# Routed rows cut into 16 tiles of 256 and 7 tiles of 128 slots in place of 23 of 256

## The diff under test

The slots are now 39 blocks of 128: 16 tiles of 256 slots and 7 of 128 slots, 23 tiles still. They run in the order wide, wide, narrow, seven times, and then two wide ones. Each tile still loads both weight matrices. In layer 1 a narrow tile keeps the high and the low part of its 128 rows side by side as one operand of 256 columns, so that two matmuls (low weights and high weights, each by both parts) take the place of three; VectorE then adds the two halves of the result out of PSUM and ScalarE's gelu reads that sum. (The narrow product thus also holds the term low by low.) Layer 2 of a narrow tile is done for one half of rows in place of two. w1 is split in halves by output column rather than by input half, and TensorE waits for each half of w1 and of w2 by itself. The steps of tiles are all written out, where 16 of them were a loop of two. The routing in the setup stage works out more values: eight operations, one per expert, are replaced by a few over all experts at once, and small ones are added. The rest of the diff (row loads and stores, the transposes, row statistics and copies) only follows the widths and the order. The core:

```diff
     SLOTS = 256
     HALVES = SLOTS // P
-    TILES = (T * TOP + ME * (SLOTS - 1)) // SLOTS
+    BLOCKS = (T * TOP + ME * (P - 1)) // P
+    WIDE = 16
+    NARROW = BLOCKS - WIDE * HALVES
+    TILES = WIDE + NARROW
+    ZEROED = 21
...
-        mT_hi = sb("mT_hi", [P, KD * SLOTS], F32R, late)
-        mT_lo = sb("mT_lo", [P, KD * SLOTS], F32R, late)
+        mT = sb("mT", [P, 2 * KD * SLOTS], F32R, late)
...
+        mT_hi, mT_lo = mT[:, 0:KD * SLOTS], mT[:, KD * SLOTS:2 * KD * SLOTS]
+        mT4 = mT[:, 0:KD * SLOTS].rearrange("p (k t n) -> p k t n", k=KD, t=2)
...
-        def steps_of_tiles(eng, step):
-
-            last_pair = (TILES - 2) // 2 * 2
-            step(Graph(1, 0, 1))
-            second_pair(step)
-            pairs_of_graphs(eng, step, 4, last_pair)
-            for n in range(last_pair, TILES):
+        ORDER = []
+        for n in range(NARROW):
+            ORDER += [2 * n, 2 * n + 1, WIDE + n]
+        ORDER += [WIDE - 2, WIDE - 1]
+
+        def halves(j):
+
+            return HALVES if ORDER[j] < WIDE else 1
+
+        def uses(j, h):
+
+            return sum(1 for i in range(j) if halves(i) > h)
+
+        def narrow(j):
+
+            return sum(1 for i in range(j) if halves(i) == 1)
+
+        def rows_of(j):
+
+            at = ORDER[j] * SLOTS if halves(j) == HALVES else WIDE * SLOTS + (ORDER[j] - WIDE) * P
+            return slice(at, at + halves(j) * P)
+
+        def steps_of_tiles(step):
+
+            for n in range(1, TILES):
                 step(Graph(n, n // 2, n % 2))
...
             def high_w1(j):
                 act.wait_ge(sem("w1_in"), (j + 1) * 16)
-                for k in range(KD):
-                    nc.scalar.copy(m1h[:, k, :], wraw[:, k * F:(k + 1) * F]).then_inc(sem("w1_hi"), 1)
+                for c in range(2):
+                    f = slice(c * F // 2, (c + 1) * F // 2)
+                    nc.scalar.copy(m1h[:, :, f], w1raw[:, :, f]).then_inc(sem("w1_hi"), 1)
...
                 for q in range(KF // 2):
-                    act.wait_ge(sem("layer1_done"), j * 4 + (q + 1))
-                    wait_from(act, sem("h_split"), (j - 1) * 4 + (q + 1))
-                    nc.scalar.activation(h_hi[g.par][:, q * 512:(q + 1) * 512], bank[2 + q][:, :], ACT.Gelu)
-                    nc.scalar.activation(hf[q][:, :], bank[2 + q][:, :], ACT.Gelu).then_inc(sem("gelu"), 1)
+                    if halves(j) == HALVES:
+                        act.wait_ge(sem("layer1_done"), j * 4 + (q + 1))
+                        wait_from(act, sem("h_split"), (j - 1) * 4 + (q + 1))
+                        nc.scalar.activation(h_hi[g.par][:, q * 512:(q + 1) * 512], bank[2 + q][:, :], ACT.Gelu)
+                        nc.scalar.activation(hf[q][:, :], bank[2 + q][:, :], ACT.Gelu).then_inc(sem("gelu"), 1)
+                    else:
+                        act.wait_ge(sem("h_summed"), narrow(j) * 4 + (q + 1))
+                        nc.scalar.activation(h_hi[g.par][:, q * 256:(q + 1) * 256], hf[q][:, 0:256], ACT.Gelu)
+                        nc.scalar.activation(hf[q][:, 256:512], hf[q][:, 0:256], ACT.Gelu).then_inc(sem("gelu"), 1)
...
-            for e in range(ME):
-
-                step_done(nc.vector.scalar_tensor_tensor(
-                    out=sc3[0][:, e, :], in0=rk3[:, e, :], scalar=first_slot[:, e:e + 1], in1=oh3[:, e, :],
-                    op0=ALU.add, op1=ALU.mult))
-            dve.wait_ge(sem("routed"), count)
...
+            then_wait(nc.vector.tensor_tensor(sc3[0], rk3, for_all(2), ALU.is_ge))
+            step_done(nc.vector.tensor_tensor(own3[:, 1, :], own3[:, 1, :], own3[:, 0, :], ALU.subtract))
+            then_wait(nc.vector.tensor_tensor(sc3[1], sc3[0], for_all(0), ALU.mult))
+            step_done(nc.vector.tensor_tensor(own3[:, 1, :], own3[:, 1, :], wide_tile[:, :], ALU.mult))
+            then_wait(nc.vector.tensor_tensor(sc3[0], sc3[1], for_all(1), ALU.add))
+            step_done(nc.vector.tensor_tensor(texp_f[:, :], own3[:, 1, :], own3[:, 0, :], ALU.add))
+            then_wait(nc.vector.tensor_tensor(sc3[1], sc3[0], rk3, ALU.add))
             step_done(nc.vector.tensor_scalar(texp_i[:, :], texp_f[:, :], float(ME - 1), None, ALU.min))
-            dve.wait_ge(sem("routed"), step_done(nc.vector.tensor_scalar(
-                first_slot[:, :], base[:, :], float(SLOTS), None, ALU.mult)))
-            for e in range(ME):
-
-                step_done(nc.vector.scalar_tensor_tensor(
-                    out=sc3[0][:, e, :], in0=rk3[:, e, :], scalar=first_slot[:, e:e + 1], in1=oh3[:, e, :],
-                    op0=ALU.add, op1=ALU.mult))
-            dve.wait_ge(sem("routed"), count)
-            dve.wait_ge(sem("routed"), step_done(nc.vector.tensor_reduce(
-                slot_f[:, :], scan[0][:, :].rearrange("p (e g) -> p g e", e=ME), AX.X, ALU.add)))
+            then_wait(nc.vector.tensor_tensor(sc3[0], sc3[1], oh3, ALU.mult))
+            then_wait(nc.vector.tensor_reduce(
+                slot_f[:, :], scan[0][:, :].rearrange("p (e g) -> p g e", e=ME), AX.X, ALU.add))
...
             def low_rows(j):
                 dve.wait_ge(sem("m_hi"), j + 1)
-                nc.vector.tensor_tensor(mT_lo[:, :], bank[0][:, :], mT_hi[:, :].bitcast(F32),
-                                        ALU.subtract).then_inc(sem("m_split"), 1)
-
-            def low_w1(j, parts=range(KD)):
-                for k in parts:
-                    dve.wait_ge(sem("w1_hi"), j * 2 + (k + 1))
-                    nc.vector.tensor_tensor(m1l[:, k, :], wraw[:, k * F:(k + 1) * F],
-                                            m1h[:, k, :].bitcast(F32), ALU.subtract).then_inc(sem("w1_split"), 1)
+                if halves(j) == HALVES:
+                    low = nc.vector.tensor_tensor(mT_lo, bank[0][:, :], mT_hi.bitcast(F32), ALU.subtract)
+                else:
+                    low = nc.vector.tensor_tensor(mT4[:, :, 1, :], bank[0][:, 0:D].rearrange("p (k n) -> p k n", k=KD),
+                                                  mT4[:, :, 0, :].bitcast(F32), ALU.subtract)
+                low.then_inc(sem("m_split"), 1)
+
+            def sum_h(j):
+                for q in range(KF // 2):
+                    dve.wait_ge(sem("layer1_done"), j * 4 + (q + 1))
+                    wait_from(dve, sem("h_split"), (j - 1) * 4 + (q + 1))
+                    nc.vector.tensor_reduce(
+                        hf[q][:, 0:256].rearrange("p (m n) -> p m n", m=2),
+                        bank[2 + q][:, :].rearrange("p (m t n) -> p m n t", m=2, t=2), AX.X, ALU.add).then_inc(
+                        sem("h_summed"), 1)
+
+            def low_w1(j, parts=range(2)):
+                for c in parts:
+                    dve.wait_ge(sem("w1_hi"), j * 2 + (c + 1))
+                    f = slice(c * F // 2, (c + 1) * F // 2)
+                    nc.vector.tensor_tensor(m1l[:, :, f], w1raw[:, :, f], m1h[:, :, f].bitcast(F32),
+                                            ALU.subtract).then_inc(sem("w1_split"), 1)
 
             def low_w2(j, last_tile=False):
                 for q in range(2):
                     dve.wait_ge(sem("w2_hi"), j * 2 + (q + 1))
                     lo = W2_AT[last_tile] + HW + q * HW // 2
-                    last = nc.vector.tensor_tensor(msplit[:, lo:lo + HW // 2],
-                                                   wraw[:, HW + q * HW // 2:HW + (q + 1) * HW // 2],
-                                                   msplit[:, lo - HW:lo - HW // 2].bitcast(F32), ALU.subtract)
-                last.then_inc(sem("w2_split"), 1)
+                    nc.vector.tensor_tensor(msplit[:, lo:lo + HW // 2],
+                                            wraw[:, HW + q * HW // 2:HW + (q + 1) * HW // 2],
+                                            msplit[:, lo - HW:lo - HW // 2].bitcast(F32), ALU.subtract).then_inc(
+                        sem("w2_split"), 1)
 
             def tile_step(g):
                 low_w2(g.n - 1)
+                if halves(g.n) == 1:
+                    sum_h(g.n)
...
-            def layer1(j, parts=range(KF // 2)):
+            def layer1(j):
                 pe.wait_ge(sem("m_split"), j + 1)
-                pe.wait_ge(sem("w1_split"), (j + 1) * KD)
-                for q in parts:
+                for q in range(KF // 2):
+                    if q % 2 == 0:
+                        pe.wait_ge(sem("w1_split"), j * 2 + q // 2 + 1)
                     wait_from(pe, sem("gelu"), (j - 1) * 4 + (q + 1))
                     for m in (2 * q, 2 * q + 1):
+                        f = slice(m * P, (m + 1) * P)
+                        to = bank[2 + q][:, (m % 2) * SLOTS:(m % 2 + 1) * SLOTS]
                         for k in range(KD):
-                            f, s = slice(m * P, (m + 1) * P), slice(k * SLOTS, (k + 1) * SLOTS)
-                            last = split_product(nc.tensor, bank[2 + q][:, (m % 2) * SLOTS:(m % 2 + 1) * SLOTS],
-                                                 (m1h[:, k, f], m1l[:, k, f]), (mT_hi[:, s], mT_lo[:, s]),
```

(126 more changed lines are left out.)

66 lines of the change are left out of this document (33 added, 33 removed).

## The program it belongs to

```python
x = x + _L0_gnn_ref(_layernorm(x), adj, nodemask, Wqk, Wv)            # 64 graphs x 128 nodes x 256
x = x + _L0_ffn_ref(_layernorm(x), W_gate, b_gate, W_thr, b_thr, W_exp, b_exp)   # 8 dense experts
x = x + _L1_gnn_ref(_layernorm(x), adj, W1, b1, W2, b2, W3, b3)
x = x + _L1_ffn_ref(_layernorm(x), expert_weights, expert_indices, w1, w2)

def _L1_ffn_ref(x, expert_weights, expert_indices, w1, w2):   # 2048 rows of x are routed
    NUM_EXPERTS, TOP_K = 8, 2
    order = jnp.argsort(expert_indices.reshape(-1))           # 4096 assignments, sorted by expert
    bin_ids = expert_indices.reshape(-1)[order]
    token_ids = order // TOP_K
    xg = x_flat[token_ids]
    for e in range(NUM_EXPERTS):                              # w1[e]: 256 x 1024, w2[e]: 1024 x 256
        h = jax.nn.gelu(xg @ w1[e], approximate=False)
        y = jnp.where((bin_ids == e)[:, None], h @ w2[e], y)
    out = zeros.at[token_ids].add(expert_weights.reshape(-1)[order][:, None] * y)
```

## Where the time went without the edit

| what | value |
|---|---|
| median of 3 runs | 1169.27 us (1169.03 to 1171.54) |
| profiled execution, its own time | 1173.6 us |
| its span in the profile | 1171.5 us |
| TensorE busy, share of the span | 95% |
| VectorE, ScalarE, GpSimd busy | 77%, 49%, 54% |
| mean granted TensorE clock | 0.977 of full |

### One profiled run, no edit

The page is one execution under the profiler, slowest core; times in us unless marked ns, Lnnn a source line. Parts: engine busy times, 40 slices in busy tenths (PEclk is TensorE's granted clock), DMA queues, the critical chain, the costliest instruction groups (busy, mean ns, idle before and its releaser), DMA issues.

```text
span 1171.5 us, 28261 instructions
## 1 busy us (share of the span) xinstructions
PE 1112.0 (95%) x7123; PEld 983.1 (84%) x7123; DVE 897.7 (77%) x2586; ACT 571.6 (49%) x1569; POOL 630.5 (54%) x958
## 2 busy tenths in 40 slices
PE   3889995999999998999999999999999999999997
PEld 2666674788888888999999998888888888888886
DVE  6687774788888875777777774788888888888883
ACT  2666563243333447676776774333433343333332
POOL 3253331366666656677676773355555555555442
PEclk8999998999999998999999999999999999999997
DMA  6566655121122224666666762122222222222100
GB/s 167 168 193 213 217 172 177 36 71 65 67 69 74 92 68 162 200 214 221 218 194 220 222 201 86 48 65 72 65 78 69 74 65 67 74 65 78 56 20 21
DMA packets 129951, 137.83 MB, mean 118 GB/s; under 512 B 15772, under 2 KB 121720, under 8 KB 129912
## 3 DMA queue, kind: packets, MB, share of 16 engines
q1 hardware_dynamic: 126840, 128.99, 35.2%
q0 software_dynamic: 3072, 8.39, 2.1%
HBM read 98.02 MB, written 39.32 MB: 117 GB/s over the span
## 4 chain that ended last, share of the span: by engine, by line
PE 82%; DVE 7%; issue 5%; POOL 2%; ACT 2%; DMA 2%; SPq 1%; DVEq 0%; POOLq 0%; ACTq 0%
PE bank L89 22%; PE bank L90 21%; PE bank L91 21%; PE bank L1500 8%; PE bank L1515 2%; PE bank L1416 2%; DVE msplit L1307 1%; PE bank L1402 1%; PE bank L1445 1%; PE bank L1456 1%; DVE msplit L1300 1%; DMA xa<-in_x_dram 1%; POOL rstd L336 1%; DVE xn L343 1%; PE bank L1483 1%
## 5 line engine op out<-in xcount | busy, mean ns | idle before, releaser
L89 PE MATMUL bank<-wsplit,xT_lo 128*128 128x512 f32 x512 | 209.5, 409 | 1.6 <-ACT my L912 1.6
L90 PE MATMUL bank<-wsplit,xT_hi 128*128 128x512 f32 x512 | 203.6, 398 | 0.0
L91 PE MATMUL bank<-wsplit,xT_hi 128*128 128x512 f32 x512 | 202.6, 396 | 0.0
L681 POOL TENSOR_TENSOR h_lo<-hf,h_hi 128x512 fp32r<-128x512 f32 x92 | 158.3, 1747 | 35.9 <-ACT hf L907 35.7
L1202 DVE SCALAR_TENSOR_TENSOR even<-bank,gw,even 128x256 f32<-128x256 f32 x320 | 152.8, 478 | 28.1 <-PE bank L91 24.3
L600 POOL TENSOR_TENSOR aT_lo<-aT,aT_hi 128x256 fp32r<-128x256 f32 x126 | 93.8, 745 | 141.5 <-ACT aT L828 140.3
L823 ACT CAST aT_hi<-bank 128x256 fp32r<-128x256 f32 x190 | 71.1, 374 | 130.8 <-PE bank L1500 129.2
L333 POOL TENSOR_SCALAR veps<-mv 128x1 f32<-128x1 f32 x128 | 28.4, 222 | 172.9 <-DVE mv L327 165.5
L91 PEld LDWEIGHTS bank<-wsplit,xT_hi 128*128 128x128 f32 x512 | 96.8, 189 | 23.7
L89 PE MATMUL bank<-mT_hi,msplit 128*128 128x256 f32 x368 | 107.0, 291 | 6.8 <-issue 4.6
L89 PE MATMUL bank<-gnn_hi,aT_lo 128*128 128x256 f32 x384 | 109.7, 286 | 0.9 <-DVE aT_lo L1143 0.9
(11 more groups left out here) (195 smaller groups left out, 3240.8 us busy)
## 6 DMA issues: line engine op xcount, KB each, us to landing
wraw<-in_L_ffn_w_dram SPq DMA_DIRECT2D x46, 1024.0 KB, 5.3
kept<-st SPq DMA_DIRECT2D x64, 192.0 KB, 1.9
xa<-in_x_dram SPq DMA_DIRECT2D x64, 128.0 KB, 2.2
vin<-kept SPq DMA_DIRECT2D x64, 128.0 KB, 2.1
xin<-in_x_dram SPq DMA_DIRECT2D x64, 128.0 KB, 2.2
out_dram<-xo SPq DMA_DIRECT2D x64, 128.0 KB
routed_x<-zeros SPq DMA_DIRECT2D x23, 256.0 KB, 2.2
mx<-routed_x SPq DMA_DIRECT2D x23, 256.0 KB, 2.7
```

The lines of the kernel that those rows point to most:

```text
L89: pe.matmul(out, lhs_lo, rhs_hi, start=first, stop=False)
L90: pe.matmul(out, lhs_hi, rhs_lo, start=False, stop=False)
L91: return pe.matmul(out, lhs_hi, rhs_hi, start=False, stop=last)
L681: nc.gpsimd.tensor_tensor(h_lo[g.par][:, q * 512:(q + 1) * 512], hf[q][:, :], h_hi[g.par][:, q * 512:(q + 1) * 512].bitcast(F32), ALU.subt ...
```

## Timing with the edit

The kernel needs nearly the same time, 0.39% more.

The time went up from 1169.96 us to 1174.12 us (medians of 20 runs each): a ratio of 1.0039, 95% interval 1.0027 to 1.0052. The runs of the changed kernel also spread more, 1170.27 to 1180.58 us against 1167.98 to 1171.54 us.

What follows compares the result with a forecast made beforehand. The prediction took TensorE to bound the stage of tiles: 33.5 us of matmuls removed less 14 us of new waits, with routing about even, gave 19.5 us gained and 1150 us. The range was 1140 to 1163 us, with 0.88 for faster.

Steps and rivals of the forecast that it cites:

- TensorE's saving: Layers 1 and 2 of narrow tiles: 40 matmuls fewer at 0.12 us, 4.8 us each, at most 33.5 us for seven.
- TensorE bounds the stage: Stage of tiles: TensorE sets the pace, 11.95 us a tile, with 96 matmuls of about 0.12 us without a gap.
- 2 us of new waits for each narrow tile: Stage of tiles: new waits take back 2 us of each narrow tile's saving, 14 us in all.
- strongest way to the other side: VectorE's reductions delay splits and weight loads: 5.5 us waits against 4.8 saved per narrow tile, about 1174 us; slower given 0.08.
- The reductions: VectorE, before the next tile's rows and w1: four new per narrow tile, 0.7 to 1.0 us each, 3 to 4 us.
- splits of 2.35 us and of 2.94 us: Weight splits in the stage of tiles: lengths taken as 2.35 us for one split and 2.94 us for w1's.
- The w2 load: Stage of tiles: a weight load lands in 5.3 us, starting only after the split before it; cycle about 9 us.
- The routing: Setup stage: eight dependent operations of 4.61 us go, five wide ones and a dozen small ones come, about even.

## Review

### Why the prediction was wrong

**Main cause.** The narrow tiles took 4.8 us of matmuls each from TensorE, but not from the chain that set the time. Three tiles went round a ring of 37.5 us that holds no matmul: VectorE's w2 split, four reductions, ScalarE's gelu, the next w1's split, the row statistics, the next w2 split, and a 5.6 us load of w2 that can start only then. With the ring's three removable parts taken out together (a second raw w2 buffer, no reductions, GpSimd's subtraction cut to 16 columns) and the same matmuls, three tiles took 31.64 us and the kernel 1135.3 us, 0.9694 of the time before, against 1.0039 with the change as it is.

**TensorE's saving, 40 matmuls at 0.12 us per narrow tile, 33.5 us in all: right.** It gives 3 x 11.95 - 4.8 = 31.05 us for three tiles, and 31.64 was measured with the three parts taken out, 0.6 us more, which is about the time that TensorE still stood idle there (3.6 of 199 us, in 6.3 such rounds). The whole stage was then 33.4 us shorter than in the kernel before with GpSimd's subtraction cut (245.3 against 278.6 us).

**That TensorE bounds the stage: true by a hair only.** The pace was read from one of the first steps, 11.95 us, where nearly all later ones took 12.25 us. The prediction saw that TensorE waits up to 0.3 us for the w2 split and that this wait would grow, but not what stood behind it: in the loop the way from the transposes over ScalarE, VectorE's two splits and the row statistics to the start of layer 2 was 0.3 us longer than TensorE's own. With GpSimd's subtraction cut, the kernel before ran at 11.95 us a tile throughout and took 0.9916 of its time. A chain that ties with the bound has nothing to give when the bound gets shorter.

**The step that failed: "2 us of new waits for each narrow tile".** Three tiles took 37.5 us where 36.8 less 4.8 would have been the full saving, so the waits were 5.5 us a narrow tile, 38 us in all and not 14. The mechanism was the one named as the strongest way to the other side (VectorE's reductions delay the splits, and the splits the loads), with its 5.5 us and its 1174 us; it was given 8% for slower. That its time agrees to 0.1 us with the median is partly luck, since it had no term for GpSimd and none for the routing. What went wrong was to price each wait by its own cycle (9 us for one weight buffer) and not to follow the order of the engines round from one w2 split to the next over three tiles.

**The reductions, estimated at 3 to 4 us: 2.47 us measured for four** (680 ns each). Their own length was over-estimated and their effect under-estimated, since they also put VectorE between TensorE and gelu: ScalarE waited for them 33.8 us in seven tiles. Without them the kernel took 1155.6 us, 0.9846 of before, 1.9% less than with them.

**VectorE and GpSimd: missing from the sum.** The prediction took splits of 2.35 us and of 2.94 us from the first steps as they stood. In the loop of the kernel before each split already took 3.5 us beside GpSimd's subtraction, and in the changed kernel one w2 split in three took 4.54 us, just ahead of the load that nothing hides. The six splits of three tiles did not get longer in sum (20.9 us before, 17.9 after); what changed is that before TensorE's work covered all but 0.3 us of them a tile, and now they were part of what set the pace. With that subtraction cut (the low part of gelu's output left out), each half took 1222 ns, and the changed kernel 1151.0 us (0.9815), 2.2% less than it took with it: the largest of the three single effects.

**The w2 load: right in kind.** A second raw buffer alone gave 1163.3 us (0.9929), 1.1% less than without. The three single effects add up to 5.2%, the three together gave 3.4%: they are parts of one ring, and once it is shorter than TensorE's own 31 us, TensorE sets the pace. What was not run: a second raw buffer for w1, or another order of wide and narrow tiles.

**The rest of the change.** Written-out steps and finer splits with wide tiles only took 1167.3 us (0.9965), so they hide no loss. Against that the changed kernel takes 0.7% more, about 8.7 us, for the narrow tiles and the new routing together.

**The routing, called about even: wrong too.** The prediction counted eight operations of 4.61 us as work that goes. One of the eight took 3.44 us of that, because it stood beside a GpSimd subtraction of 3.42 us (19.45 against 19.43 us). In two other runs with the old routing (the kernel before with GpSimd's work cut in the stage of tiles, and the one with written-out steps and wide tiles only) the wait fell on another instruction, and the eight took 1.39 us. So 1.39 us of work went, the new operations came, and the wait stayed: in the changed kernel it falls on an instruction of one element per partition, 3.26 us. In those two runs the stage of tiles starts at 430.9 us, and in the changed kernel and its four variants at 432.7 to 433.6 us. The routing thus costs about 2 us at the start of the stage, near half of the 4.2 us by which the medians differ; the 0.2 us between the two traces hide it, because the profiled run of the kernel before was a long one.

### What to carry to other kernels

Before taking work from the engine that is busy 99% of a stage, follow the chain of the others once round without it: a wait of a few tenths that ends in every step means a tie, and then the saving goes into waits. Work added between two engines (here a reduction ahead of gelu) can cost its place in the order and not only its length, and a single raw buffer turns every delay of its reader into a later load. Read the pace and the lengths from the steady part of a stage, not from its first steps: here the first steps had 11.95 us and splits of 2.35 us, and the loop 12.25 us and 3.5 us. An instruction that is much longer than others of its size may be waiting for another engine; look at what runs beside it before its length is counted as work that can go.

### What the runs showed of the hardware

VectorE and GpSimd slow each other. A VectorE subtraction of 128x1024 out of two SBUF tensors took 1222 ns with GpSimd nearly idle, and 2.27 us (4.54 for two) beside GpSimd's 128x512 subtractions, which themselves took 1.76 us each there (7.05 for four) against 1.28 us at least. The Trainium skill, "SBUF — State Buffer", section "Who interferes with whom", says that a VectorE instruction with two SBUF inputs contends with a GpSimd instruction that reads SBUF, and calls the port pair that they share an exclusive lock. The trace agrees that these subtractions contend. It also says that `tensor_reduce` never contends on trn2; the trace agrees, with 677 to 684 ns for all 28 reductions of the changed kernel, some of them beside GpSimd's subtraction, and 675 to 685 ns with GpSimd nearly idle. The row normalisation, a `tensor_scalar` of 256 elements with one full-size SBUF input, took 1.38 us in place of 0.41 when a GpSimd subtraction had started 0.06 us before it.

The block can last as long as GpSimd's instruction. In the setup stage of all eight traces, one VectorE instruction that starts up to 0.6 us after GpSimd's subtraction of 128x1536 (3.4 to 3.8 us) takes 2.9 to 3.4 us and ends 0.02 to 0.3 us behind it; its like takes under 0.5 us elsewhere. It is not the same instruction in every trace: of one element per partition in the changed kernel (3.26 us; it took 0.16 us in the run with the second raw buffer, where the wait fell on the instruction behind it).

TensorE's granted clock stayed at 1.00 between 451 and 650 us of the changed kernel while TensorE was idle for 25 of 199 us in gaps of up to 1.2 us.
